# Earlier softmax sums and a later transpose in a fused two-layer transformer kernel

## The edit

- On DVE, in odd steps, the sum of the exponentials and its inverse now stand ahead of part 0 of the feed-forward slot. Before, the sum stood behind part 0, and the inverse behind part 1 and the router's rows.
- On PE, the slot that transposes the feed-forward's hidden rows (slot 2) now stands behind the output product, where it stood ahead of it.
- The product of layernorm C moves to ACT for groups 0 to 3 as well; before, DVE did it for these.

```diff
@@ trunk_tensor, step
                 turn_probs(n, s, first)
+                if s % 2 == 0:
+                    output(s, G, prev, lay, first)
                 if f["s"] == 2:
                     slot(**f)
-                if s % 2 == 0:
-                    output(s, G, prev, lay, first)
@@ trunk_scalar, slot
-                if s == 4 and c is not None and c >= ACT_ROWS:
+                if s == 4 and c is not None:
                     scale_rows(c, 1, fy, fy, "C")
@@ trunk_vector, slot
-                    if at == (4, 3) and c < ACT_ROWS:
-                        scale_rows(c, 1, fy, "C")
@@ trunk_vector, step
-                part(0)
-
                 if has_sums and s % 2 == 1:
                     exp_sums(n, p4, before)
+                if has_sums and (s % 2 == 1 or s >= STEPS):
+                    invert_sums(n, p4, before)
+                part(0)
                 part(1)
                 for u, t in routes(n):
                     route(u, t)
                 if n == LIST_AT:
                     early_list()
-                if has_sums and (s % 2 == 1 or s >= STEPS):
-                    invert_sums(n, p4, before)
                 part(2)
```

## The program it belongs to

```python
x = x + L0_xattn(ctx, layernorm(x), ctx, Wq, Wk, Wv, Wo)        # 16 heads of 64, causal softmax
x = x + L0_ffn(layernorm(x), w_gate, w_up, w_down)              # blockwise fp4 rounding, silu(gate) * up, 352 wide
x = x + L1_xattn(layernorm(x), ctx, Wq, Wk, Wv, Wk_ip, Wv_ip, Wo, bo)  # two softmaxes: keys 0..76 and 77..127
x = x + L1_ffn(layernorm(x), rw1, rb1, rw2, rb2, w1, b1, w2, b2)  # router, top 2 of 8 experts, 512 wide
```

## The kernel as it stood

| | before |
|---|---|
| median of 3 runs (lowest to highest) | 646.17 us (645.74 to 648.44) |
| the profiled execution's own time | 647.51 us |
| its span | 645.8 us |
| PE busy | 590.5 us, 91% |
| weight loads of PE (PEld) busy | 545.4 us, 84% |
| DVE busy | 490.3 us, 76% |
| ACT busy | 463.8 us, 72% |
| POOL busy | 306.7 us, 48% |

### One profiled run, no edit

One profiled execution on the slowest core, in us unless ns is written; L12 is line 12 of the kernel. 1 busy time (PEld: TensorE's weight loads), 2 busy tenths in 40 slices (PEclk: granted clock), 3 DMA queues, 4 the chain that ended last, 5 costly groups with the idle time before them and its releaser, 6 DMA issues.

```text
span 645.8 us, 16401 instructions
## 1 busy us (share of the span) xinstructions
PE 590.5 (91%) x5665; PEld 545.4 (84%) x5665; DVE 490.3 (76%) x1255; ACT 463.8 (72%) x1347; POOL 306.7 (48%) x444
## 2 busy tenths in 40 slices
PE   5898999999989999999998999999999988989990
PEld 5787989888878889999987988989888967979980
DVE  5589897697887978879798897696587675674654
ACT  5987999888888886666766666767865465666763
POOL 4275354344353434353535452535337765465550
PEclk9999999999999999999999999999999999998995
DMA  9800000000000000326667120000001032222215
GB/s 218 279 2 3 2 2 3 1 2 2 1 2 1 3 17 2 131 49 126 114 114 130 30 83 1 3 2 2 2 2 33 31 111 54 56 60 66 79 50 200
DMA packets 49626, 33.33 MB, mean 52 GB/s; under 512 B 9524, under 2 KB 46104, under 8 KB 49544
## 3 DMA queue, kind: packets, MB, share of 16 engines
q1 hardware_dynamic: 47272, 27.61, 17.9%
q0 software_dynamic: 2272, 4.67, 2.2%
HBM read 17.64 MB, written 14.63 MB: 50 GB/s over the span
## 4 chain that ended last, share of the span: by engine, by line
PE 52%; DVE 14%; ACT 12%; issue 11%; POOL 7%; DMA 3%; SPq 1%; POOLq 0%; DVEq 0%; ACTq 0%
PE ps_j L646 6%; PE ps_t L799 5%; PE ps_h L815 5%; ACT scores L1082 5%; PE ps_h L833 5%; PE ps_s L861 5%; PE ph L1826 4%; PE ps_j L404 4%; PE py L1837 4%; PE ps_j L406 3%; PE ps_j L405 3%; POOL probs L1640 3%; PE pf L733 2%; PE pf L676 2%; DVE scores L1346 2%
## 5 line engine op out<-in xcount | busy, mean ns | idle before, releaser
L1640 POOL TENSOR_TENSOR probs<-scores,rsums 128x308 f32<-128x308 f32 (+1 forms) x192 | 150.9, 801 | 179.1 <-DVE rsums L1382 178.8
L1045 ACT ACTIVATE probsT<-ps_t 128x512 f32<-128x512 f32 x128 | 76.2, 595 | 53.0 <-PE ps_t L799 52.3
L1082 ACT ACTIVATE scores<-scores,neg_max 128x128 f32<-128x128 f32 x256 | 91.6, 397 | 5.8 <-DVE neg_max L1352 5.8
L799 PE MATMUL ps_t<-ident,probs 128*128 128x128 f32 x512 | 77.7, 274 | 9.6 <-POOL probs L1640 9.5
L1374 DVE TENSOR_REDUCE sums<-scores 128x4 f32<-128x308 f32 (+2 forms) x156 | 66.1, 458 | 25.2 <-ACT scores L1086 23.5
L815 PE MATMUL ps_h<-probsT,V 128*64 128x128 f32 x1024 | 70.0, 279 | 6.1 <-ACT probsT L1045 3.9
L799 PEld LDWEIGHTS ps_t<-ident,probs 128*128 128x128 f32 x512 | 58.7, 140 | 13.7 <-POOL probs L1640 12.6
L833 PE MATMUL ps_h<-Wo,headsT 128*128 128x128 f32 x512 | 68.1, 276 | 0.7 <-ACT headsT L1038 0.7
L815 PEld LDWEIGHTS ps_h<-probsT,V 128*64 128x64 f32 x1024 | 54.7, 136 | 14.9 <-ACT probsT L1045 6.9
L833 PEld LDWEIGHTS ps_h<-Wo,headsT 128*128 128x128 f32 x512 | 62.2, 192 | 1.5 <-ACT headsT L1038 1.4
L861 PE MATMUL ps_s<-KT,QT 64*128 64x128 f32 x800 | 59.0, 288 | 0.8 <-ACT KT L927 0.8
(11 more groups left out here) (248 smaller groups left out, 1626.5 us busy)
## 6 DMA issues: line engine op xcount, KB each, us to landing
xs_scratch<-xs SPq DMA_DIRECT2D x8, 1032.0 KB, 8.2
xt<-xs_scratch SPq DMA_DIRECT2D x39, 64.5 KB, 1.9
w1b<-in_L_ffn_w_dram SPq DMA_DIRECT2D x1, 2048.0 KB, 9.5
big_raw<-in_L_ffn_w_dram SPq DMA_DIRECT2D x8, 256.0 KB, 3.8
ysum<-y_scratch SPq DMA_DIRECT2D x4, 512.0 KB, 5.3
Wo<-in_L_xattn_Wo_dram SPq DMA_DIRECT2D x2, 512.0 KB, 5.4
out_dram<-x_sb SPq DMA_DIRECT2D x4, 256.0 KB, 2.4
x_sb<-in_x_dram SPq DMA_DIRECT2D x3, 256.0 KB, 9.2
```

Source lines behind the costliest of these rows:

```text
L799: ins = nc.tensor.transpose(ps_pT[:, j * S:(j + 1) * S], probs[s % 2][:, j, :], ident[:, :])
L1045: nc.scalar.activation(probsT[(s - 2) % 4][:, :, :].rearrange("p h s -> p (h s)"), ps_pT[:, :], ACT.Copy).then_inc(SS["pT_copied"], 1)
L1082: ins = nc.scalar.activation(scores[s % 4][:, j, :], scores[s % 4][:, j, :], ACT.Exp, bias=neg_max[:, 0, s % 4, j:j + 1], **total)
L1640: ins = nc.gpsimd.tensor_tensor(probs[(s - 1) % 2][:, :, k0:k1], scores[r][:, :, k0:k1], rsums[:, r, i, :].rearrange("p (h a) -> p h a", a ...
```

## Timing with the edit

The edit cost 2.0% of the run time.

The changed kernel takes 660.87 us (median of 10 runs, 659.33 to 664.49) against 648.45 us for the kernel before in the same rounds: a ratio of 1.0195, 95% interval 1.0169 to 1.0221. It is slower by 1.95%, about 12 us, where 643.5 us had been forecast. The profiled executions have spans of 656.8 us (the execution took 658.58 us) and 645.8 us.

The account below looks back on a forecast made before the run. PE, busy 91% of the span, was taken to set the pace. Gains of 3.4 and 2.1 us gave an upper bound of 5.5 us; half kept, 646.2 - 2.7 = 643.5 us, range 638.5 to 648.5.

Parts of the forecast that it names:

- The earlier sums free PE from waits for the probabilities, 3.4 us: PE's waits for POOL's probabilities, 6.8 us between 120 and 520 us; half counted, 3.4 us, as only odd steps change.
- what comes back would be only half of the gain: PE meets its next wait and DVE stands for the exponential; of at most 5.5 us, 2.7 us is kept.
- POOL's earlier start as a pure gain: In odd steps POOL's product starts at least 0.4 us earlier, likely over 1 us, closing a PE wait of 0.61 us.
- The transposes of the hidden rows get the time of the output product, 2.1 us: On PE, transposes behind the output product gain its time, longer than the longest wait of 0.8 us; 2.1 us should close.
- The product of the normalisation on ACT counts nothing: Moving it frees DVE from four waits of 1 us each; no PE wait hangs on it, so nothing is counted.
- The strongest way to slower: Late exponentials delay feed-forward work, DVE's row maxima and PE, 0.4 us in each of twelve groups: 651 us; slower 0.16.

## Afterwards

### Why the prediction was wrong

The prediction was 643.5 us with a range up to 648.5 us; the kernel took 660.87 us. The cause of the added time is the new order on DVE: the earlier sums and inverse push back the centring of layernorm C (slot 4), and they start POOL's product while DVE quantises (slots 5 and 7). With the old order put back in these slots alone, the kernel took 648.74 us, where the kernel before took 648.97 us. Step by step:

- *The earlier sums free PE from waits for the probabilities, 3.4 us.* In part this happened: with nothing else in the way, steps 13 and 19 gained 1.51 and 0.80 us, and PE's wait for the probabilities over the whole span fell from 9.5 to 5.9 us. The step that failed is the next one, that what comes back would be only half of the gain. It was several times the gain: from step 35 on the trunk lost 13.1 us, since the centring that was pushed back on DVE had a more urgent reader than the probabilities had, and since POOL's earlier work held up DVE. At steps 63, 73 and 85 to 89 the kernel with nothing but the product on ACT moved loses 1.7 us too.
- *First part of the main cause: the centring stood behind the sums.* In the odd steps of slot 4, ACT's mean square needs the centred rows and stands ahead of ACT's other work of that step. ACT waited 1.81 us instead of 0.71 us at step 41, and its copies and exponentials came 1.1 us late. With the centring alone put back in front, the kernel took 654.46 us, 6.4 us less.
- *Second part: POOL's earlier product collided with DVE's quantisation.* The prediction counted POOL's earlier start as a pure gain. But some of DVE's operations that then ran beside this product, or beside the POOL operation that follows it, stood until POOL's instruction ended: the operation with the rounding constant (MAGIC) on 128x256 took 0.95 us on average instead of 0.28 us, one 128x44 operation 1.49 us instead of 0.19 us. With the inverse alone put back behind these operations in slots 5 and 7, the kernel took 654.23 us, 6.6 us less. With both put back it took 648.74 us, a ratio of 1.0008 (0.9985 to 1.0030) to the kernel before, which accounts for the loss.
- *The form of this collision.* In step 35 DVE's 128x44 operation started 0.12 us behind POOL's and ended 0.04 us behind its end. The Trainium skill, "SBUF — State Buffer", section "Who interferes with whom", says that DVE and GpSimd share a port pair, that `tensor_scalar` can take it in some of its modes, and that the engine that issues first "gets the shared pair for the whole instruction". The trace agrees: POOL issued first there, and DVE stood for nearly the whole of its instruction. In the kernel before the order was the other way round, and there POOL paid: its product took 1.71 us beside DVE's `q_xn` product, 1.04 us where it ran alone.
- *The transposes of the hidden rows get the time of the output product, 2.1 us.* This failed, because the edit of PE changes nothing: the slot that transposes falls in steps 19, 29, 39 and so on, only odd ones, and the output product stands in even steps. PE's program has the same instructions in the same order in both kernels, and the wait stayed (2.1 us before, 2.0 us after). Reading the schedule would have told this.
- *The product of the normalisation on ACT counts nothing.* Nearly so: moved alone it gave 650.08 us, ratio 1.0018 (0.9998 to 1.0039). Its trace loses 0.8 us at steps 63 and 73, at a granted clock of 1.00.
- *The strongest way to slower* named the right side, feed-forward work slipping behind the sums (651 us), but the wrong price and cause: late exponentials. DVE's waits for exponentials at the sums, over the whole span, rose only from 25.2 to 28.1 us.

The kernel with both orders put back does not keep the 1.9 us by which it was ahead at step 35; in its trace it is 1.2 us behind at the end of the trunk. Of these 3.0 us the product on ACT takes 0.8 us, and 1.2 us fall around the one stretch of its trunk with the granted clock at 0.50, behind a wait of PE of 2.03 us. The remaining 1.0 us was not separated, and why the clock fell behind this wait and not behind the one of 1.89 us at the same place of the kernel before stays open.

### What to carry to other kernels

Before an operation is moved ahead on an engine that has room to spare, ask for each operation it overtakes who reads that one, and what stands behind the reader in its own order: here a delay of 1.1 us on a DVE with 76% busy time came out as 1.1 us of the kernel, by way of one ACT instruction at the head of its step. Ask also which engine the moved result starts, and what it will run beside: an earlier start of POOL was worth less than the time DVE then stood (with the inverse alone put back, 6.6 us came back). Work out from the schedule whether a reorder takes place at all before counting a gain for it.

### What the runs showed of the hardware

The size of the stall beside POOL had not been expected: it went by what was left of POOL's instruction and not by DVE's own work, so that the smallest operations were hit the hardest (0.19 to 1.49 us). In all eight steps of slot 7 the first of the 128x44 operations (L1148) ended 0.04 us behind the end of POOL's product and took 0.35 to 0.53 us, instead of 0.18 us. A reduction of DVE was not hit: the maximum of 0.85 us at 134.65 us (0.89 us in the kernel before) ran beside POOL's product of 1.04 us, and neither was longer for it.

The waits had a second price. In the changed kernel PE stood idle from 139.0 us to 140.67 us, behind the stalled DVE, and the granted clock then fell. The windows of the changed kernel (stretch, its length, PE busy (matmuls), PEld, DVE, ACT and POOL likewise, granted clock, DMA share, GB/s):

```profile
139.00:140.00 1.00, 0.00 (x0) 0.00 (x0) 1.00 (x4) 0.00 (x0) 0.43 (x1) 1.00 0.02 8
140.00:141.00 1.00, 0.33 (x3) 0.34 (x4) 1.00 (x3) 0.30 (x1) 0.61 (x1) 1.00 0.00 0
...
142.00:143.00 1.00, 1.00 (x10) 0.70 (x10) 1.00 (x3) 1.00 (x3) 0.00 (x0) 0.50 0.00 0
143.00:144.00 1.00, 1.00 (x12) 1.00 (x12) 1.00 (x3) 1.00 (x6) 0.00 (x0) 0.50 0.00 0
...
145.00:146.00 1.00, 1.00 (x8) 1.00 (x8) 1.00 (x4) 0.41 (x2) 1.00 (x2) 0.84 0.06 16
```

At 0.50, the lower level of 1.2 GHz, work of PE took longer: the 16 score products that ran from 141.25 us into this stretch took 1.52 us, where they took 1.16 us in the kernel before at full clock. The same happened once more behind a wait of 1.85 us near 353 us. A wait of PE does not always have this price: in the changed kernel another wait of 1.85 us ended at 398.06 us, and PE of the kernel before stood for 1.89 us until 340.80 us; the clock stayed at 1.00 behind both.
